# Projecting the next block's queries one step early in the four preparing steps, and splitting queries one step later

**Profiler page.** The page is one execution under the profiler, slowest core; times in us unless marked ns, Lnnn a source line. Parts: engine busy times, 40 slices in busy tenths (PEclk is TensorE's granted clock), DMA queues, the critical chain, the costliest instruction groups (busy, mean ns, idle before and its releaser), DMA issues.

```text
span 3960.1 us, 147413 instructions
## 1 busy us (share of the span) xinstructions
PE 3731.3 (94%) x65855; PEld 1702.9 (43%) x65856; DVE 3349.4 (85%) x3595; ACT 2668.0 (67%) x2617; POOL 436.5 (11%) x229
## 2 busy tenths in 40 slices
PE   2789999999999999999999999999999999999999
PEld 1544443444344444444444444444444444444333
DVE  5668988888888988888898888889788788888887
ACT  3457777777777667667677667667666766766663
POOL 3101010010001001101101100111000110100121
PEclk8889999999999999999999999999999999999999
DMA  5322212221132223223222323323222222222223
GB/s 206 113 76 60 73 53 61 61 71 56 57 85 86 74 86 91 75 69 95 81 75 79 93 63 93 91 64 92 67 65 77 75 83 61 84 63 61 80 84 109
DMA packets 364209, 315.81 MB, mean 80 GB/s; under 512 B 158168, under 2 KB 312248, under 8 KB 362932
## 3 DMA queue, kind: packets, MB, share of 16 engines
q1 hardware_dynamic: 362852, 297.93, 25.3%
q10 hardware_dynamic: 720, 8.39, 0.5%
HBM read 230.74 MB, written 75.48 MB: 77 GB/s over the span
## 4 chain that ended last, share of the span: by engine, by line
PE 72%; DVE 10%; issue 9%; ACT 7%; DMA 1%; SPq 1%; DVEq 0%; POOL 0%; ACTq 0%; POOLq 0%
PE ps L1067 29%; PE ps L1231 17%; PE ps L1217 15%; ACT prob L899 5%; DVE acc L1768 5%; PE ps L1132 3%; PE ps L1161 2%; PE ps L1101 2%; PE ps L1155 1%; DVE zc L1714 1%; ACT r L845 1%; DVE y L1789 1%; SPq L431 1%; DVE qb L1671 1%; DVE phqT L1708 1%
## 5 line engine op out<-in xcount | busy, mean ns | idle before, releaser
L899 ACT ACTIVATE prob<-ps 128x2048 f32<-128x2048 f32 x1024 | 1923.8, 1879 | 600.5 <-PE ps L1217 596.6
L1768 DVE TENSOR_TENSOR acc<-acc,prob 128x2048 f32<-128x2048 f32 x896 | 2056.5, 2295 | 102.7 <-ACT prob L899 87.6
L1231 PE MATMUL ps<-prob,v 128*32 128x512 f32 x8192 | 1092.0, 605 | 0.0
L1217 PE MATMUL ps<-q_hi,k_hi 32*128 32x512 f16 x4096 | 420.1, 384 | 95.8 <-ACT prob L899 90.1
L1067 PE MATMUL ps<-x_hi,w_hi 128*32 128x512 f16 x4096 | 413.2, 384 | 1.9 <-ACT dl L855 1.2
L1067 PE MATMUL ps<-x_lo,w_hi 128*32 128x512 f16 x4096 | 412.2, 382 | 0.0
L1067 PE MATMUL ps<-x_hi,w_lo 128*32 128x512 f16 x4096 | 411.9, 382 | 0.0
L1217 PE MATMUL ps<-q_hi,k_lo 32*128 32x512 f16 x4096 | 410.1, 374 | 0.6 <-issue 0.6
L1217 PE MATMUL ps<-q_lo,k_hi 32*128 32x512 f16 x4096 | 409.7, 374 | 0.0
L1231 PEld LDWEIGHTS ps<-prob,v 128*32 128x32 f32 x8192 | 161.3, 107 | 434.1 <-issue 434.0
L1067 PE MATMUL ps<-wop_hi,fin 128*32 128x512 f16 x4096 | 343.0, 381 | 4.7 <-DMA y<-in_x 3.0
(11 more groups left out here) (263 smaller groups left out, 4288.2 us busy)
## 6 DMA issues: line engine op xcount, KB each, us to landing
x_hi<-xhi_scratch SPq DMA_DIRECT2D x64, 512.0 KB, 6.2
x_lo<-xlo_scratch SPq DMA_DIRECT2D x64, 512.0 KB, 7.4
x_in<-in_x SPq DMA_DIRECT2D x64, 256.0 KB, 7.0
rq<-rq_scratch SPq DMA_DIRECT2D x64, 256.0 KB
rdl<-rdl_scratch SPq DMA_DIRECT2D x64, 256.0 KB
y<-in_x SPq DMA_DIRECT2D x64, 256.0 KB, 6.0
out<-y SPq DMA_DIRECT2D x64, 256.0 KB, 5.9
rden<-rden_scratch SPq DMA_DIRECT2D x63, 256.0 KB
```

Source lines behind the costliest of these rows:

```text
L899: s_.activation(prob[i % 3][:], ps[:, 0:HG, :], ACT.Exp, bias=-SHIFT, scale=inv_c[:, g:g + 1] if wide else 1.0 / CQK).then_inc(exped, 2)
L1217: last = t_.matmul(bank[h], kk[rows32(h), cols128(kt)], qq[rows32(h), :], start=(kk is kh and qq is qh), stop=(kk is kl and not wide))
L1231: last = t_.matmul(bank[OUT][rows32(h), :], v[m // NB % 2][:, kt, rows32(h)], prob[i % 3][:, h, :], start=(kt == 0), stop=(kt == TT - 1))
L1768: v_.tensor_tensor(acc[:], acc[:], prob[i % 3][:], ALU.add).then_inc(summed, 1)
```

**Timings so far.**

| what | value |
|---|---|
| median of 3 runs | 3966.68 us (3965.66 to 3967.72) |
| the profiled execution's own time | 3962.01 us |
| its span | 3960.1 us |
| TensorE matmuls busy | 3731.3 us (94%) |
| VectorE busy | 3349.4 us (85%) |
| ScalarE busy | 2668.0 us (67%) |
| chain that ended last | PE 72%, DVE 10%, issue 9%, ACT 7% |
| the four preparing steps | about 115 to 241 us of the span |
| TensorE busy, granted clock, 112 to 241 us | 98.3 us of 129, 0.79 to 0.90 |
| TensorE busy, granted clock, 1000 to 2000 us | 973.67 us of 1000, 1.00 |

**Computes.**

```python
xn = layernorm(x)                                  # x: 4 x 2048 x 512, 16 heads of 32
# branch 1: causal linear attention, phi(t) = elu(t) + 1
q, k, v = phi(xn @ wq), phi(xn @ wk), xn @ wv
S_kv, z = S_kv + k v^T, z + k                      # running over the sequence
o = (q S_kv) / (q z + EPS);  a = o @ wo
# branch 2: softmax attention with normalised queries, and gates on its output
q, k, v = heads(x @ Wq.T + bq), heads(x @ Wk.T + bk), heads(x @ Wv.T + bv)
q_scaled = (q / norm(q) + query_embedding) * softplus(temperature)
h = softmax(q_scaled k^T / sqrt(32)) v
out = (h * gates(h)) @ Wp.T + bp
y = x + a + out
```

**Modification.**

- Blocks 1, 2 and 3: the queries are projected at turn 11 of the step before, ahead of the turning of phi(k), into bank 3 (a score bank, idle in preparing steps); ScalarE squares and keeps them at turn 12 of that step. `qb` has two buffers. The order of all other blocks' query projections stays.
- In preparing steps the turned denominators use bank 3 too, at turn 2 behind `sum_q`.
- In all steps, for three of four blocks: scaling and splitting of the queries (VectorE and ScalarE) move from turns 11 to 13 to turn 2 of the next step.
- In all steps: `linear_den` stands ahead of the second `key_query` (turn 15); the split and store of `h` move from turn 12 to 14; `turn_dl` and `turn_r` are plain matmuls with the identity in place of transposes.

```diff
+def deferred(s):
+    n = prepared(s)
+    return n if n is not None and n % NB < NB - 1 else None
...
+        def q_bank(n):
+            return bank[3] if n < NB else X1
+        def dl_bank(p):
+            return bank[3] if p < NB - 1 else X0
...
# SyncE and VectorE
-                    if kt == 12 and mp is not None:
+                    if kt == (14 if s < LIGHT else 12) and mp is not None:
...
# ScalarE
             def keep_q(n):
-                act.wait_ge(qlo_done, n)
-                s_.activation(qb[:], X1, ...)
+                if n > 1:
+                    act.wait_ge(qlo_done, n - 1)
+                s_.activation(qb[n % 2][:], q_bank(n), ...)
...
+                    if kt == 2 and deferred(s - 1) is not None:
+                        split_q(deferred(s - 1))
...
-                    if kt == 12 and n is not None:
+                    if kt == 12 and n is not None and n + 1 < NB:
+                        square_q(n + 1)
+                        keep_q(n + 1)
+                    if kt == 12 and n is not None and deferred(s) is None:
                         split_q(n)
...
# TensorE
-                t_.transpose(X0[0:HG * BT, 0:P], dl[:]..., ident[:])
+                t_.matmul(dl_bank(p)[0:HG * BT, 0:P], dl[:]..., ident[:], start=True, stop=True)
...
-                t_.transpose(X1[0:HG * BT, 0:P], rns[:]..., ident[:])
+                t_.matmul(X1[0:HG * BT, 0:P], rns[:]..., ident[:], start=True, stop=True)
...
-                    if kt == 0 and n is not None:
+                    if kt == 0 and n == 0:
+                        query(n)
+                    if kt == 0 and n is not None and n >= NB:
                         pe.wait_ge(dl_kept, n)
                         query(n)
...
                         if p is not None:
                             pe.wait_ge(am_ready, 2 * p + 2)
-                            turn_dl(p)
+                            if s >= 0:
+                                turn_dl(p)
...
                         sum_q(n)
+                        if p is not None and s < 0:
+                            turn_dl(p)
                         key(n)
...
+                    if kt == 11 and n is not None and n + 1 < NB:
+                        pe.wait_ge(qb_done, n + 1)
+                        pe.wait_ge(rdl_kept, n)
+                        query(n + 1)
                     if kt == 11:
...
                     if kt == 15 and n is not None:
-                        if n >= NB - 1:
-                            pe.wait_ge(am_ready, 2 * n + 1)
-                        key_query(n, 1)
                         pe.wait_ge(kv_kept, n + 1)
                         if out_tile(s) is not None:
                             pe.wait_ge(y_done, out_tile(s) + 1)
                         linear_den(n)
+                        if n >= NB - 1:
+                            pe.wait_ge(am_ready, 2 * n + 1)
+                        key_query(n, 1)
...
# VectorE (scale_q before the sum of the turn, split_q behind it)
+                        if deferred(s - 1) is not None:
+                            scale_q(deferred(s - 1))
...
+                    if kt == 2 and deferred(s - 1) is not None:
+                        split_q(deferred(s - 1))
...
-                    if kt == 11 and n is not None:
+                    if kt == 11 and n is not None and deferred(s) is None:
                         scale_q(n)
...
-                    if kt == 13 and n is not None:
+                    if kt == 13 and n is not None and deferred(s) is None:
                         split_q(n)
```

More of the change, by code:

```diff
@@ L300, in build @@
         a3 = cursor[0]
-        qb, sq = sb("qb", [P, BN]), sb("sq", [P, BN])
+        qb, sq = [sb(f"qb{i}", [P, BN]) for i in range(2)], sb("sq", [P, BN])
         rq_c, rq = sb("rq_c", [HG * BT, P]), sb("rq", [P, BN])
@@ L798, in square_q @@
                 act.wait_ge(ssq_mm, n)
[L799 removed]
+                s_.activation(sq[:], q_bank(n), ACT.Square, bias=bqs[:, g:g + 1], scale=1.0 / XS)
             def keep_q(n):
                 g = n // NB % NG
[L803 to L804 removed]
+                if n > 1:
+                    act.wait_ge(qlo_done, n - 1)
+                s_.activation(qb[n % 2][:], q_bank(n), ACT.Identity, bias=bqs[:, g:g + 1], scale=1.0 / XS).then_inc(qb_done, 1)
             def keep_ss(n):
@@ L819, in split_q @@
                 act.wait_ge(qs_done, n + 1)
-                s_.activation(q_hi[n % NRING][:], qb[:], ACT.Identity, bias=c2[:, g:g + 1]).then_inc(qhi_done, 1)
+                s_.activation(q_hi[n % NRING][:], qb[n % 2][:], ACT.Identity, bias=c2[:, g:g + 1]).then_inc(qhi_done, 1)
             def split_k(n):
@@ L920, in step @@
                             keep_out(mp)
-                        if n is not None:
+                        if n is not None and (n == 0 or n >= NB):
                             square_q(n)
                     if kt == 1:
-                        if n is not None:
+                        if n is not None and (n == 0 or n >= NB):
                             keep_q(n)
@@ L929, in step @@
                         keep_ss(n)
+                    if kt == 2 and deferred(s - 1) is not None:
+                        split_q(deferred(s - 1))
+                    if kt == 2 and n is not None:
                         split_k(n)
@@ L1095, in query @@
                 weights_in(Q_, n // NB)
-                project(X1, Q_, n, range(KC)).then_inc(q_proj, 1)
+                project(q_bank(n), Q_, n, range(KC)).then_inc(q_proj, 1)
             def total(m, bk=X2):
@@ L1111, in turn_dl @@
                 pe.wait_ge(rdl_done, p + 1)
-                t_.transpose(X0[0:HG * BT, 0:P], dl[:].rearrange("p h t -> p (h t)"), ident[:]).then_inc(rdl_turned, 1)
+                t_.matmul(dl_bank(p)[0:HG * BT, 0:P], dl[:].rearrange("p h t -> p (h t)"), ident[:], start=True, stop=True).then_inc(rdl_turned, 1)
             def mean_k(g):
@@ L1166, in turn_r @@
                 pe.wait_ge(rns_done, n + 1)
-                t_.transpose(X1[0:HG * BT, 0:P], rns[:].rearrange("p h t -> p (h t)"), ident[:]).then_inc(rq_mm, 1)
+                t_.matmul(X1[0:HG * BT, 0:P], rns[:].rearrange("p h t -> p (h t)"), ident[:], start=True, stop=True).then_inc(rq_mm, 1)
             def sum_k(n):
@@ L1257, in step @@
                             total(mp)
-                    if kt == 2 and p is not None:
+                    if kt == 2 and p is not None and s >= 0:
                         pe.wait_ge(rdl_kept, p + 1)
@@ L1670, in scale_q @@
                 dve.wait_ge(qb_done, n + 1)
-                v_.tensor_tensor(qb[:], qb[:], rq[:], ALU.mult).then_inc(qs_done, 1)
+                v_.tensor_tensor(qb[n % 2][:], qb[n % 2][:], rq[:], ALU.mult).then_inc(qs_done, 1)
             def split_q(n):
@@ L1676, in split_q @@
                 dve.wait_ge(qhi_done, n + 1)
-                v_.scalar_tensor_tensor(q_lo[n % NRING][:], qb[:], c2[:, g:g + 1], q_hi[n % NRING][:], ALU.add, ALU.subtract
+                v_.scalar_tensor_tensor(q_lo[n % NRING][:], qb[n % 2][:], c2[:, g:g + 1], q_hi[n % NRING][:], ALU.add, ALU.subtract
                                         ).then_inc(qlo_done, 1)
@@ L1747, in keep_rdl @@
                 dve.wait_ge(rdl_out, p * 16)
-                v_.tensor_copy(rdl_c[:], X0[0:HG * BT, 0:P]).then_inc(rdl_kept, 1)
+                v_.tensor_copy(rdl_c[:], dl_bank(p)[0:HG * BT, 0:P]).then_inc(rdl_kept, 1)
             def divide_o(p):
```

**After the run.** The edit saved 1.3% of the run time.

The changed kernel takes 3915.47 us (median of 4 runs, 3912.87 to 3920.05) against 3966.17 us: ratio 0.9874, 95% interval 0.9857 to 0.9891. That is 50.7 us less, with about 7 us of uncertainty either way. The forecast was 3944 us. The two profiled executions are 42 us apart, since that of the changed kernel was its slowest run (3920.05 against 3962.01 us); a second profile of it, of 3913.87 us, is 48 us away.

What follows compares the result with a forecast made beforehand. The prediction took one block's chain to bound the preparing steps and TensorE the other 60; about 14 us saved in the former and 9 us in the latter made 23 us less, 3944 us, range 3930 to 3957 us.

Steps and rivals of the forecast that it cites:

- the term for the 60 attention steps: Steps after the four preparing ones: TensorE bounds, no work is removed, shorter waits of key_query save 9 us.
- The preparing steps: Four steps before attention, one block's chain alone: 13.2 + 5 - 4.5, about 14 us less.
- turn 13, wait for add_o: key_query's 12.0 us wait in all: moved splits and later split of h clear VectorE; about a third counts.
- About a third reaches the end: Of key_query's waits of 12.0 and 15.5 us, about a third becomes time, 9 us, as ScalarE often is next.
- The wait for the mask: key_query's 15.5 us wait in all: moved splits clear VectorE ahead of the mask; about a third counts.
- the clock: Preparing steps: fewer pauses give TensorE more clock, speeding key_query and the query projection; 5 us saved over three steps.
- Taking the scaling of the queries out of the way of phi(q): Three of four preparing steps: phi(q) no longer stands behind the scaling on VectorE; 6.0 us saved.
- The wait for phi(k) in the three steps: Preparing steps: the early query fills TensorE's wait for phi(k) in three steps, about 3.4 us saved.
- new waits for the masks: Preparing steps: no query projection left while VectorE masks the second pair of heads; 1.5 us in three steps, 4.5 us lost.
- the kept queries: Preparing steps: TensorE no longer waits for ScalarE to keep the queries, 3.8 us saved.
- The other side: Splits at turn 2 hold up VectorE and ScalarE, 0.5 us in 60 steps: 3983 us; slower by over 0.2% 0.05.

**Why the prediction was wrong: direction right, the gain half of what was measured.**

The measured outcome is 50.7 us less (3966.17 to 3915.47 us), against 23 us forecast. The step that failed is the term for the 60 attention steps: I let a third of 27.5 us of waits reach the end, 9 us, and gave the plain matmuls nothing. Measured are 39.6 us. TensorE is busy 97% of these steps, and turns of each got shorter, 38 of the profile's 42 us: by the later split of h (14.7 us), linear_den ahead of key_query (12.1 us) and the two turns as plain matmuls (11 us). That is the main cause. The preparing steps, where I had put 14 us, gave 2 to 6. The part that gives the change its name, the early query, accounts for less: with it alone taken back the kernel took 3918.54 us, and 3919.65 beside 3913.59 us, so 3 and 6 us more; added alone to the kernel before, it took 3955.58 against 3965.45 us.

| term | forecast | measured |
|---|---|---|
| preparing steps, total | -14 us | -2.1 and -6.1 us in two profiles |
| turn 13, wait for add_o | a third of 12.0 us | 14.7 us (0.33 us in each of 44 steps) |
| turn 15, linear_den ahead of key_query | a third of 15.5 us, by another mechanism | 12.1 us (0.25 us in each of 16, 0.18 us in each of 44) |
| turn 7, norms turned by a plain matmul | nothing | 7.4 us (0.12 us in each of 60) |
| turn 1, denominators turned by a plain matmul, other parts too | nothing | 3.9 us (0.08 us in each of 16, 0.06 us in each of 44; 3.3 us with the matmuls alone) |

(The sums are of unrounded turns.)

1. **"About a third reaches the end"**, because ScalarE would be next in line, was a guess without a row, and wrong. TensorE waited 0.27 us in each of 44 steps (12.0 us) until VectorE had added the output product, since the split of h stood ahead of it. With the split and store of h at turn 14 alone the kernel took 3946.38 us, and turn 13 was 0.33 us shorter in each of those steps. Here, with TensorE busy 97%, the removed wait became time in full. Moving the queries' scaling and splitting alone (3951.48 us) gave 0.23 us of the same wait, not more on top.

2. **The wait for the mask was no wait.** The forecast took 15.5 us of key_query's idle time, named after the mask in 17 places, as a wait that the clearer VectorE would end. Fifteen of the places are in the early attention steps, each with 0.84 us of idle weight loads, and turn 15 lasted 3.21 us in most of these and in most of the later steps, where no mask was named. The same 0.84 us stood ahead of key_query in those later steps without a named engine. So the idle time was that of any start of key_query behind the weighing, changes of tile shape included (weights of 128 rows by 32 columns, then of 32 by 128), and the trace put it down to the semaphore that came last. With linear_den moved ahead of key_query and nothing else, 3951.95 us, turn 15 lost 0.22 us or more in all steps but one, 0.25 us in the mean. With key_query instead moved ahead of the weighing, which also halves the changes of shape from four to two, it lost 0.27 us in the 44 steps where the mask was ready; in the other 16 it got 0.84 us longer, and the kernel gained nothing (3965.99 us). About 0.11 us goes with each change (a start 1.00 us after the weighing's in place of 0.89 us). The Trainium skill's page "TensorEngine Tiling (Array Packing)", section Key Properties, says that "Changing tiling mode (not just tile) drains the TensorE"; the traces agree, with these 0.11 us.

3. **The plain matmuls were left out of the sum.** I took a turn by transposition and a turn by matmul as equal. With both turns as plain matmuls and nothing else the kernel took 3948.13 us; turn 7 was 0.12 us shorter in all steps, 7.4 us, and turn 1 3.3 us shorter in all. It isn't the transposing mode as such: the same plain matmul with weights padded from 16 to 128 columns made turn 7 0.21 us longer than before (3975.53 us). Sixteen columns fit the 32-column tiles of the neighbours, so that two changes of shape fall away and other tiles run beside it, and that is worth more than the second pass of f32, 0.11 us. The Trainium skill's page "TensorEngine Tiling (Array Packing)", section "Gotcha 2: Feature Incompatibilities", has it that column tiling excludes the transpose mode for f32 input, which fits: the transposing turn starts at 1.00 us, like the wide one.

4. **The preparing steps gave 2 to 6 us, not 14.** Without the clock the terms came to 8.7 us of waits. TensorE's idle time from 112 us to attention's start, all rows together, was 32.1 us before and is 26.0 and 26.9 us in two profiles, so 5 to 6 us less. Taking the scaling of the queries out of the way of phi(q) was to end 6.0 us of waiting in three steps; 4.6 us of it stayed, 1.54 us in each (it was 1.99, 1.54 and 2.50 us). With the early query taken back the same 1.54 us stood there in each step, so it is not the early query that kept it: it is what stood second in the queue, ScalarE's keeping of the turned phi(k) and a weight split ahead of phi(q). With only the weight split moved behind phi(q) the wait was gone in these three steps (3911.25 us), though the waits for the masks grew from 4.0 to 6.4 us. The wait for phi(k) in the three steps was 2.6 us and not 3.4: I had taken three quarters of the total, but 2.0 of its 4.6 us are the fourth step's. And stalls inside the projections, 2.8 and 2.2 us, came new. The 4.5 us of new waits for the masks were sized about right (1.3 us in each of three steps), and the 3.8 us for the kept queries went as forecast. The early query does have a price of its own: as it runs ahead of the turning of phi(k), phi(q) came 5.1 us after phi(k) instead of 3.8 us. With it moved behind the turning, attention started at 230.6 us instead of 239.8 or 235.8, and the time was 3907.79 us (ratio 0.9855 to the kernel before, against 0.9874 and 0.9865; the intervals overlap).

5. **No clock came back.** I had added 5 us since fewer pauses should have let TensorE run at its upper level. From 112 to 240 us the mean granted clock was 0.83 before, and 0.82 and 0.84 in two profiles after. In the changed kernel's second preparing step the clock stood at 0.50 (1.2 GHz) from 166 to 176 us, after waits of 0.7 and 1.5 us for ScalarE and for phi(q) ahead of sixteen matmuls of key_query; those took 2.08 us, and 1.16 us at the upper level in the third. A stall of 1.97 us at 149.4 us came before another stretch at 1.2 GHz. What pauses lower the clock was not separated. But the clock did matter: in three profiles that run the same program up to the fourth step, it was 0.85, 0.88 and 0.89 from 112 us to block 3's phi(k), which began at 225.1, 221.1 and 218.9 us. With the early query behind the turning it was 0.92, and phi(k) began at 216.3 us; how much of that is the order and how much the spread is not shown.

6. **The other side did not come.** Splitting the queries at turn 2 of the next step was to cost up to 0.5 us in each of 60 steps. Turns 2 to 6 changed by less than 0.1 us in the mean: VectorE and ScalarE have gaps there.

What stays open: by whole runs the single parts save more (15.4 us for the matmuls, 19 us for the late split of h) than their turns show (10.6 and 14.6 us); the difference lies within the 6 us of the intervals. How much of 50.7 us the preparing steps hold is known to about 6 us only, the distance between profiles of the same program there. The stalls inside the projections stand in every profile with the early query and hardly in one without it; their mechanism is not known.

**What to carry to other kernels.**

Where TensorE is busy nearly all the time, price every change in its program per step and in full: order matmuls so that those with the same tile shape stand together, and keep a small f32 turn as a plain matmul if its weights fit the neighbours' column tile, as a transposition if they are 128 columns wide. Moving a product earlier for the sake of its shape can bring a true wait forward, as with key_query ahead of the weighing, so compare whole times too. A wait that a row names is only a wait if the turn gets longer by it; compare the length of turns with and without the named releaser before counting on it. In a serial start-up chain fill a wait with work only behind the instruction that others wait for, and look for what stands second in the queue before counting a removed wait as time. Take the waits step by step: a total over four steps hides that one step holds half of it.

**What was not expected of the hardware.**

- A change of tile shape on TensorE costs about 0.11 us each time, at 2.4 GHz, and its idle time shows at the weight loads, put down to "issue" or to whatever semaphore came last (0.84 us ahead of key_query in either case, the change of shape being a part of it).
- A plain f32 matmul of 128 moving columns leaves two records 0.11 us apart; a transposing one leaves one. Four wide turns took 0.50 us by transposition (1511.07 to 1511.57 us in the changed kernel) and 1.00 us as plain matmuls.
- Two profiles of the same kernel differ by 4 us in the 120 us of preparing steps, and by 2 us in the 3,680 us behind. Up to the fourth preparing step three profiles of the same program differ by 6 us, and the one with the lowest mean granted clock (0.85) is the latest, the one with the highest (0.89) the earliest.
